# Turned rows of blocks copied by VectorE in the first pass too, with the sums over heads one place later

## The chip, the cores and the metric

The kernel runs on one core of one Trainium2 chip. The metric is the time of one execution in microseconds on the device (us); the time shown is the median of several runs of the same program. Beside it stands one execution taken with the hardware profiler, from which all rows come.

## The reference

Input is x, 4 sequences of 1024 rows of 128 numbers, in f32. It goes through a feed-forward layer at half weight, an attention layer, and the same feed-forward layer again:

```python
x = x + 0.5 * _L0_ffn_ref(_layernorm(x), ...)
x = x + _L0_attn_ref(_layernorm(x), ...)
x = x + 0.5 * _L0_ffn_ref(_layernorm(x), ...)
```

`_L0_ffn_ref` is a causal softmax attention with 16 heads of 8, a layernorm, and a mixture of 8 experts (128 to 512 to 128, gelu between), of which each row takes the two with the highest gate and adds their results, weighted. `_L0_attn_ref` is a linear attention, in which keys and queries pass through elu + 1 and the sum over the keys is taken for each row alone, over its 16 heads, and then an MLP (128 to 512 to 128):

```python
kv = jnp.einsum('bhnd,bhne->bnde', fk, v)
qkv = jnp.einsum('bhnd,bnde->bhne', fq, kv)
qk = jnp.einsum('bhnd,bnd->bhn', fq, fk.sum(axis=1))
attn = qkv / (qk[..., None] + 1e-06)
...
h = gelu(_ln(x + attn @ wo + bo) @ fc_w + fc_b)
return x + attn + (h @ proj_w + proj_b)
```

## The kernel before

The function `ffn` runs twice, as `f1` and `f2` (the first and the second pass). Each time it has an attention stage and then the stage `experts`. In the first pass `linear` is true, and `experts` carries the whole linear attention and its MLP besides, beside the expert blocks. The change touches `experts` in the first pass alone.

**Blocks.** The 4096 rows are eight quads of 512 rows (4 tiles of 128), two quads to a group, so four groups. In a group the rows are sent by GpSimd to a buffer in memory, sorted by expert (`send`, line 439), as 23 blocks of 128 rows, each block with one expert. A block b is one chain: SyncE loads weights and rows (lines 1029 and 1018); TensorE turns the rows (`turn`, line 1058) into one PSUM bank; the turned rows are copied to `xbt` (`turned_rows`); four up products (line 1066); four gelus on ScalarE (line 1185); four down products (line 1076); VectorE adds the bias (`results`, line 1317); ScalarE's queue stores the result (line 1251). The bank of the turned rows is single, so the turn of block b waits for the copy of block b - 1, and the up products of b wait for the copy of b. The down products of b wait for the result of b - 2, and the result of b for the store of b - 4.

**Steps and places.** Every engine walks the same list: steps n of `STEPS` (-2 to 11 in the first pass), each with nine places k, 0 to 8. `jobs` gives the 23 blocks of group g to the steps 2g and 2g + 1: two blocks in most places (one in places 4 and 8), down to place 3 of the second step, with the last down product in place 4 and the last store in place 5. In a place with two blocks the list reads "up b, turn b + 2, down b - 1, store b - 2, up b + 1, turn b + 3, down b, store b - 1". Each engine does its jobs of a place at the place's start; TensorE and VectorE leave the last down product and its result to the end of the place, behind all other work of it. The other work of step n belongs to three quads:

- quad n - 2 (`A`): gather of the two results of each row by GpSimd (line 1430, at the end of the step before), weighted sum on VectorE (`combine`, line 1280) in place 0, a norm `ze` in place 1, two row operations on GpSimd (lines 1451, 1453), the residual sum with its moments in place 2 (line 1350), a norm to `xn` in place 3, to `z` in place 4 (line 416), then the products for queries, keys and values in places 6 and 7, and the features `feat` in place 8.
- quad n - 3 (`BB`): GpSimd forms outer products of keys and values (line 1445, one for each tile); TensorE sums them over the heads in place 1 (tiles 0 and 1) and place 2 (tiles 2 and 3), line 1113; VectorE takes the sums over heads in `attend` (a multiply on line 1292, a reduce, an add, a reciprocal, a multiply), tiles 0 and 1 in place 1, tiles 2 and 3 in place 2; the heads are turned in place 5 (line 323) and multiplied in place 6 (line 1124), and VectorE takes that product in place 6 (line 1333).
- quad n - 4 (`C`): the MLP, with products `up` in places 0 to 2 (line 1092), `down2` in place 3 (line 1099), and VectorE's sum in place 4 (line 1394).

Steps -2, -1, 2 and 4 also hold the front of a group (`front`): turning, a product (line 1148) that VectorE takes in place 2 (line 1262), norms, and gate values from which GpSimd then sends the rows in the step after (steps -1, 0, 3 and 5). Steps 8 to 11 have no blocks.

**PSUM.** One bank holds the turned rows, two the up products, two the down products, and the other three are a ring that all other products use in the order of `ring`; each waits for the event in `EMPTIED_BY` of the product three before. For the two key-value sums that event is `weighed`, the multiply of `attend` for tile 1 and for tile 3:

```python
"kv0": ("weighed", 4, 1), "kv1": ("weighed", 4, 3)
```

**Who copies the turned rows.** Before, ScalarE does it in the first pass (line 1173, the first of the two conditions below), as one of its jobs between the gelus, and VectorE in the second (line 1311, the second condition):

```python
if kind == "turn" and linear:
    turned_rows(b)
...
if kind == "turn" and not linear:
    turned_rows(b)
```

ScalarE also takes the square root of each norm (`deviations`, line 400) at the end of a place, where it waits for VectorE's moments; for the moments of the weighted sum that is place 0.

## Time and profile before

| | |
|---|---|
| median of 3 runs | 2183.38 us (2180.88 to 2193.83) |
| the profiled execution | 2187.69 us |
| its span in the trace | 2185.9 us |
| instructions | 37423 |
| TensorE busy | 1668.3 us, 76% |
| VectorE busy | 1394.4 us, 64% |
| ScalarE busy | 1189.0 us, 54% |
| GpSimd busy | 690.4 us, 32% |
| granted TensorE clock, mean | 0.851 |

The span is the time from the first to the last instruction of the profiled execution; 1.8 us of its own time lie around it. Busy times are sums over instructions, so shares of different engines overlap. In the rows, PE is TensorE's matmul and PEld its weight load, DVE is VectorE, ACT ScalarE, POOL GpSimd and SP SyncE; times are in us unless marked ns; L1292 is line 1292 of the kernel. A bracket at the end of a timeline row gives how long the engine had been idle and what ended it. The expert stage of the first pass lies between 640 and about 1240 us, that of the second pass behind 1840 us.

### The profile page before, as it was taken

How to read it: one execution, taken by the hardware profiler on the slowest of the kernel's cores; microseconds unless marked ns; L12 is line 12 of the kernel's file. 1: busy time of each engine (PE TensorE's matmuls, PEld its weight loads, DVE VectorE, ACT ScalarE, POOL GpSimd, SP SyncE). 2: the span in 40 equal slices, each digit the busy share in tenths (PEclk: the TensorE clock that was granted, in tenths of full speed). 3: DMA queues.
4: the chain of work that ended last, by engine and by line, in shares of the span. 5: the costliest groups of instructions: out<-in, count | busy, mean ns of one | idle time of the engine just before them, and what ended most of it. 6: DMA issues, size and time to landing. Idle time of an engine off the chain costs nothing. (4 is left out here: it accounts for less than half of the span.)

```text
span 2185.9 us, 37423 instructions
## 1 busy us (share of the span) xinstructions
PE 1668.3 (76%) x11682; PEld 1023.6 (47%) x11682; DVE 1394.4 (64%) x4516; ACT 1189.0 (54%) x2877; POOL 690.4 (32%) x930
## 2 busy tenths in 40 slices
PE   3478999999858666769766449999999984976680
PEld 1223333433348665658545223333343334966680
DVE  5557888889251466776697457787788925353342
ACT  2156787877525535646532217777677762554350
POOL 1012232322262343543343012222232226244623
PEclk9579999999759778989888658898899986987895
DMA  3382212120039542636100021212202002975681
GB/s 81 58 196 40 41 24 46 18 43 1 1 100 326 165 160 79 200 93 207 42 10 1 10 43 26 43 27 31 39 16 45 1 1 100 351 228 193 226 286 33
DMA packets 132062, 198.36 MB, mean 91 GB/s; under 512 B 21106, under 2 KB 95900, under 8 KB 131868
## 3 DMA queue, kind: packets, MB, share of 16 engines
q1 hardware_dynamic: 91736, 164.35, 27.2%
q0 software_dynamic: 8192, 16.79, 2.5%
q10 hardware_dynamic: 31940, 14.85, 2.4%
q8 instruction: 95, 1.56, 0.3%
q14 instruction: 99, 0.81, 0.1%
HBM read 137.96 MB, written 33.31 MB: 78 GB/s over the span
## 5 line engine op out<-in xcount | busy, mean ns | idle before, releaser
L713 ACT ACTIVATE f_pt<-ps 128x512 f32<-128x512 f32 (+3 forms) x1536 | 658.9, 501 | 304.5 <-PE ps L666 296.3
L757 DVE CUSTOM_DVE_ANT_0 f_junk<-ps,sb_mask 128x256 bf16<-128x256 f32 (+3 forms) x1024 | 451.1, 486 | 136.8 <-PE ps L637 133.5
L666 PE MATMUL ps<-f_qt,f_ka 32*128 32x512 f32 (+3 forms) x1536 | 452.2, 457 | 34.0 <-ACT f_pt L713 31.6
L637 PE MATMUL ps<-f_ka,f_qs 32*128 32x512 f32 (+3 forms) x1536 | 354.2, 469 | 70.9 <-DMA f_ka<-f_raw 39.5
L680 PE MATMUL ps<-f_pt,f_va 128*9 128x512 f32 (+3 forms) x3072 | 349.7, 530 | 0.1
L763 DVE TENSOR_REDUCE f_partial<-ps 128x2 f32<-128x1024 f32 x256 | 309.5, 1219 | 30.6 <-PE ps L637 28.7
L666 PEld LDWEIGHTS ps<-f_qt,f_ka 32*128 32x128 f32 x1536 | 209.4, 192 | 232.8 <-ACT f_pt L713 196.1
L1185 ACT ACTIVATE f_experts_h<-ps,f_experts_wb 128x128 f32<-128x128 f32 x736 | 210.2, 375 | 188.3 <-PE ps L1066 179.5
L637 PEld LDWEIGHTS ps<-f_ka,f_qs 32*128 32x128 f32 x1536 | 153.5, 197 | 310.3 <-DVE f_partial L763 80.6
L816 POOL TENSOR_TENSOR sb_gate<-sb_cst 128x1 f32<-128x1 f32 x256 | 49.4, 193 | 680.1 <-ACT f_pt L713 680.1
L1076 PE MATMUL ps<-f_experts_wb,f_experts_h 128*128 128x128 f32 x1472 | 212.4, 291 | 29.3 <-ACT f_experts_h L1185 15.2
L1066 PE MATMUL ps<-f_experts_xbt,f_experts_wb 128*128 128x128 f32 x1472 | 218.8, 297 | 8.9 <-DMA f_experts_wb<-weights 8.7
L1076 PEld LDWEIGHTS ps<-f_experts_wb,f_experts_h 128*128 128x128 f32 x1472 | 194.5, 205 | 36.1 <-ACT f_experts_h L1185 17.8
L1066 PEld LDWEIGHTS ps<-f_experts_xbt,f_experts_wb 128*128 128x128 f32 x1472 | 200.0, 211 | 14.2 <-DMA f_experts_wb<-weights 13.3
L1430 POOL DMA_INDIRECT f_experts_yab<-rows_out,sb_place x128 | 126.8, 990 | 187.2 <-DMA rows_out<-f_experts_yb 151.3
L818 POOL TENSOR_SCALAR_AFFINE_SELECT f_pt<-f_pt 128x512 f32<-128x512 f32 x256 | 162.4, 635 | 34.1 <-issue 0.2
L439 POOL DMA_INDIRECT rows_in<-sb_o,sb_place x128 | 125.0, 977 | 59.5 <-issue 35.7
L1058 PE MATMUL ps<-sb_cst,f_experts_xb 128*128 128x128 f32 x184 | 57.0, 310 | 111.3 <-ACT f_experts_xbt L1173 61.9
L1317 DVE TENSOR_TENSOR f_experts_yb<-ps,f_experts_wb 128x128 f32<-128x128 f32 x184 | 51.4, 289 | 138.9 <-PE ps L1076 106.5
L400 ACT ACTIVATE sb_sds<-sb_ves 128x4 f32<-128x4 f32 x64 | 12.3, 203 | 177.1 <-DVE sb_ves L396 177.0
L1113 PE MATMUL ps<-f_experts_pr,sb_cst 128*128 128x144 f32 x512 | 80.7, 326 | 23.5 <-POOL f_experts_pr L1445 23.5
L1113 PEld LDWEIGHTS ps<-f_experts_pr,sb_cst 128*128 128x128 f32 x512 | 79.8, 227 | 34.8 <-issue 33.8
(170 smaller groups left out, 2050.1 us busy)
## 6 DMA issues: line engine op xcount, KB each, us to landing
f_experts_wb<-weights SPq DMA_DIRECT2D x184, 578.0 KB, 5.4
f_experts_xb<-rows_in SPq DMA_DIRECT2D x184, 64.0 KB, 5.1
rows_out<-f_experts_yb ACTq DMA_DIRECT2D x184, 64.0 KB
f_qs<-f_hi SPq DMA_DIRECT2D x256, 32.0 KB
f_ka<-f_hi SPq DMA_DIRECT2D x256, 32.0 KB
rows_in<-sb_mask SPq DMA_DIRECT2D x4, 1472.0 KB
f_xt<-sb_ft SPq DMA_DIRECT2D x8, 512.0 KB, 2.9
f_qs<-f_raw SPq DMA_DIRECT2D x128, 32.0 KB
```

The costliest lines, as they stand in the source:

```text
L637: last = nc.tensor.matmul(ps[:, c0:c0 + kk1 - kk0], qs[strip(h), g, i * P:(i + 1) * P], ka[strip(h), g, kk0:kk1], start=True, stop=True)
L666: nc.tensor.matmul(bank(bank_at(it, a), width), ka[strip(h), g, j * P:(j + 1) * P], qt[strip(h), n % 2, c0:c0 + width], start=True, stop=T ...
L680: last = nc.tensor.matmul(ps[STRIP * h:STRIP * h + VW1, col:col + width], va[:, j, g * G4 + h, :], pt[:, slot(n, (half, j)), h, 0:width], ...
L713: nc.scalar.activation(pt[:, slot(n, it.x), head_of(it, a), 0:width], bank(bank_at(it, a), width), ACT.Exp, scale=SCALE).then_inc(bank_don ...
L757: last = nc.vector.tensor_tensor_reduce(junk[:, it.du % 2, a, 0:width], ps[:, at + a * BANK:at + a * BANK + width], mask[:, BANK - width:B ...
L763: nc.vector.tensor_reduce(partial[:, i - 4, x, 2 * it.y:2 * it.y + 2], both, AX.X, ALU.max).then_inc(unit_done[it.du % 2], 1)
L818: nc.gpsimd.affine_select(out=corner, in_=corner, compare_op=ALU.is_ge, fill=0.0, base=0, pattern=[[0, G4], [1, P]], channel_multiplier=-1 ...
L1066: last = nc.tensor.matmul(ps[:, col:col + ROWS], wb[:, b % W_PLACES, c * P:(c + 1) * P], xbt[:, b % T_PLACES, :], start=True, stop=True)
L1076: last = nc.tensor.matmul(ps[:, col:col + P], h1[:, b % 2, c, j * P:(j + 1) * P], wb[:, b % W_PLACES, w_at:w_at + D], start=c == 0, stop=c ...
L1113: last = nc.tensor.matmul(ps[:, at:at + 2 * HD * VW].rearrange("p (t n) -> p t n", t=2), ident, pr1[:, 2 * i:2 * i + 2, h, :, :].rearrange ...
L1185: last = nc.scalar.activation(h1[:, b % 2, c, :], ps[:, col:col + ROWS], ACT.Gelu_apprx_tanh, bias=wb[:, at, BB1_AT + c:BB1_AT + c + 1])
L1430: nc.gpsimd.indirect_dma_start(yab[:, m % 2, t, i, :], None, rows_out[g][:, :], bass.IndirectOffsetOnAxis(ap=place[:, 4 * m + t, i:i + 1], ...
```

## The change

VectorE copies the turned rows of all blocks in both passes; ScalarE no longer copies any. VectorE does this, as its other jobs, at the start of the place. `attend` moves from places 1 and 2 to places 2 and 3, and within the place it now stands ahead of `front` and the MLP's sum, behind the work of quad n - 2.

```diff
@@ block.scalar
-                    def turned_rows(b):
-                        done(act, "x_turned", b)
-
-                        done(act, "up", (b - T_PLACES + 1) * UP_BANKS - 1)
-                        nc.scalar.activation(xbt[:, b % T_PLACES, :], bank(TURN_BANK, ROWS), ACT.Copy).then_inc(s["xt_made"], 1)
-
...
                             for kind, b in jobs[n, k]:
-                                if kind == "turn" and linear:
-                                    turned_rows(b)
                                 if kind == "up":
@@ block.vector
                             for kind, b in jobs[n, k]:
-                                if kind == "turn" and not linear:
+                                if kind == "turn":
                                     turned_rows(b)
...
+                            if linear:
+                                for m in quads_at(n, BB):
+                                    if k in (2, 3):
+                                        for t in (2 * k - 4, 2 * k - 3):
+                                            attend(m, t)
                             for m in front_at(n):
                                 front(m, k)
...
-                                for m in quads_at(n, BB):
-                                    if k in (1, 2):
-                                        for t in (2 * k - 2, 2 * k - 1):
-                                            attend(m, t)
```

TensorE's, GpSimd's and SyncE's instructions keep their order. VectorE's in step 6, places 1 and 2, before: the norm `ze` (place 1), the multiply and reduce that open the sums over heads (place 1), and, behind them, results and the residual sum (place 2).

```order
L407 TENSOR_SCALAR f_experts_ze<-f_experts_acc,sb_mvs,sb_ves 128x128 x4
L1292 TENSOR_TENSOR f_experts_pr<-f_experts_feat,ps 128x1152 [waits f1_experts_kv_summed]
L1295 TENSOR_REDUCE f_experts_res<-f_experts_pr 128x144
...
L1317 TENSOR_TENSOR f_experts_yb<-ps,f_experts_wb 128x128 [waits y_stored3,down]
L1317 TENSOR_TENSOR f_experts_yb<-ps,f_experts_wb 128x128 [waits y_stored0,down]
L1350 TENSOR_TENSOR sb_x<-sb_x,f_experts_gs 128x512 [waits shifted]
L1355 TENSOR_SCALAR sb_ves<-sb_mvs 128x4
L1292 TENSOR_TENSOR f_experts_pr<-f_experts_feat,ps 128x1152 [waits f1_experts_kv_summed]
```

The same stretch of VectorE with the change:

```order
L1303 COPY f_experts_xbt<-ps 128x128 [waits up,x_turned]
L404 RECIPROCAL sb_ves<-sb_sds 128x4 [waits dev0,gained]
L407 TENSOR_SCALAR f_experts_ze<-f_experts_acc,sb_mvs,sb_ves 128x128 x4
L1309 TENSOR_TENSOR f_experts_yb<-ps,f_experts_wb 128x128 [waits y_stored3,down]
L1303 COPY f_experts_xbt<-ps 128x128 [waits up,x_turned]
L1309 TENSOR_TENSOR f_experts_yb<-ps,f_experts_wb 128x128 [waits y_stored0,down]
L1303 COPY f_experts_xbt<-ps 128x128 [waits up,x_turned]
L1342 TENSOR_TENSOR sb_x<-sb_x,f_experts_gs 128x512 [waits shifted]
L1347 TENSOR_SCALAR sb_ves<-sb_mvs 128x4
L1284 TENSOR_TENSOR f_experts_pr<-f_experts_feat,ps 128x1152 [waits f1_experts_kv_summed]
L1287 TENSOR_REDUCE f_experts_res<-f_experts_pr 128x144
```

The sums are no longer behind `ze` but behind the residual sum and its moments, and two copies of turned rows (`xbt`), each waiting for a turn, stand ahead of the residual sum.

VectorE in step 6, places 4 and 5, before: `z`, the MLP's sum `y`, the moments of it, and results of blocks up to the output product (place 6).

```order
L416 TENSOR_SCALAR f_experts_z<-sb_x,sb_mvs,sb_ves 128x128 x4
L1394 TENSOR_TENSOR f_experts_y<-sb_xn,ps 128x512 [waits f1_experts_down2]
...
L396 TENSOR_SCALAR sb_ves<-sb_mvs 128x4
L1317 TENSOR_TENSOR f_experts_yb<-ps,f_experts_wb 128x128 [waits y_stored0,down]
L1317 TENSOR_TENSOR f_experts_yb<-ps,f_experts_wb 128x128 [waits y_stored1,down]
L1317 TENSOR_TENSOR f_experts_yb<-ps,f_experts_wb 128x128 [waits y_stored2,down]
L1317 TENSOR_TENSOR f_experts_yb<-ps,f_experts_wb 128x128 [waits y_stored3,down]
L1333 TENSOR_TENSOR sb_xn<-sb_xn,ps 128x512 [waits f1_experts_o_product]
```

The same with the change:

```order
L416 TENSOR_SCALAR f_experts_z<-sb_x,sb_mvs,sb_ves 128x128 x4
L1391 TENSOR_TENSOR f_experts_y<-sb_xn,ps 128x512 [waits f1_experts_down2]
...
L396 TENSOR_SCALAR sb_ves<-sb_mvs 128x4
L1309 TENSOR_TENSOR f_experts_yb<-ps,f_experts_wb 128x128 [waits y_stored0,down]
L1303 COPY f_experts_xbt<-ps 128x128 [waits up,x_turned]
L1309 TENSOR_TENSOR f_experts_yb<-ps,f_experts_wb 128x128 [waits y_stored1,down]
L1303 COPY f_experts_xbt<-ps 128x128 [waits up,x_turned]
L1309 TENSOR_TENSOR f_experts_yb<-ps,f_experts_wb 128x128 [waits y_stored2,down]
L1303 COPY f_experts_xbt<-ps 128x128 [waits up,x_turned]
L1309 TENSOR_TENSOR f_experts_yb<-ps,f_experts_wb 128x128 [waits y_stored3,down]
L1303 COPY f_experts_xbt<-ps 128x128 [waits up,x_turned]
```

Behind the moments a copy of turned rows, which waits for a turn (`x_turned`), now follows each result; the product of line 1333 comes behind the last of them.

## Rows read from the trace of the kernel before

**Rows 1.** Windows, steps: PE, PEld, DVE, ACT, POOL busy (x); PEclk, DMA share, GB/s.

```profile
644.00:715.60 71.60, 57.61 (x443) 55.48 (x443) 8.67 (x28) 35.87 (x129) 24.32 (x26) 0.88 0.86 302
715.60:774.30 58.70, 41.75 (x309) 39.94 (x310) 33.18 (x154) 36.24 (x100) 18.45 (x16) 0.82 0.60 183
774.30:834.10 59.80, 40.31 (x214) 36.46 (x215) 35.61 (x96) 20.90 (x50) 33.95 (x29) 0.73 0.43 136
834.10:913.60 79.50, 62.53 (x469) 56.67 (x468) 59.30 (x207) 49.40 (x117) 28.21 (x21) 0.94 0.43 135
913.60:975.50 61.90, 40.08 (x250) 34.80 (x249) 40.61 (x113) 27.35 (x53) 36.02 (x31) 0.81 0.41 131
975.50:1036.30 60.80, 53.23 (x406) 48.62 (x407) 41.05 (x122) 42.67 (x108) 21.12 (x16) 0.97 0.57 177
1036.30:1091.50 55.20, 41.25 (x245) 33.27 (x244) 38.52 (x113) 28.86 (x56) 18.70 (x15) 0.84 0.18 53
1091.50:1230.00 138.50, 84.17 (x410) 63.56 (x409) 107.00 (x265) 39.02 (x55) 41.52 (x27) 0.77 0.02 4
```

**Rows 2.** ScalarE's copy, line 1173: ns min/median/max; below, TensorE's waits (us, times).

```profile
L1173 ACT ACTIVATE f_experts_xbt<-ps x92: 266/295/357, 643.8 to 1056.6; 128x128 f32<-128x128 f32 x92
...
  PE ps L1058: 61.9, 22
```

**Rows 3.** VectorE's copy in the second pass, line 1311: ns min/median/max.

```profile
L1311 DVE COPY f_experts_xbt<-ps x92: 280/292/293, 1848.1 to 2126.4; 128x128 f32<-128x128 f32 x92
```

**Rows 4.** VectorE's idle time ahead of line 1292 (us, times).

```profile
  PE ps L1113: 60.2, 9
```

**Rows 5.** Timeline, step 6, places 0 to 2: start, us, instruction, idle before.

```profile
975.50 2.85 DVE L1280 SCALAR_TENSOR_TENSOR f_experts_acc<-f_experts_yab,sb_part,sb_o 128x128 f32<-128x128 f32 x4 [6.40 <-DMA f_experts_yab<-rows_out,sb_place]
...
981.17 0.49 DVE L1317 TENSOR_TENSOR f_experts_yb<-ps,f_experts_wb 128x128 f32<-128x128 f32 x2
...
984.27 0.30 PE L1058 MATMUL ps<-sb_cst,f_experts_xb 128*128 128x128 f32 x1 [2.39 <-ACT f_experts_xbt L1173]
...
991.07 1.36 DVE L1292 TENSOR_TENSOR f_experts_pr<-f_experts_feat,ps 128x1152 f32<-128x1152 f32 x1 [8.10 <-PE ps L1113]
...
998.85 0.68 DVE L1350 TENSOR_TENSOR sb_x<-sb_x,f_experts_gs 128x512 f32<-128x512 f32 x1
...
1001.17 1.35 DVE L1292 TENSOR_TENSOR f_experts_pr<-f_experts_feat,ps 128x1152 f32<-128x1152 f32 x1
```

**Rows 6.** Timeline, step 6, places 4 to 6.

```profile
1010.66 1.12 DVE L416 TENSOR_SCALAR f_experts_z<-sb_x,sb_mvs,sb_ves 128x128 f32<-128x128 f32 x4
...
1012.80 0.27 PE L1058 MATMUL ps<-sb_cst,f_experts_xb 128*128 128x128 f32 x1
...
1014.69 0.27 PE L1058 MATMUL ps<-sb_cst,f_experts_xb 128*128 128x128 f32 x1
...
1015.45 0.49 DVE L1317 TENSOR_TENSOR f_experts_yb<-ps,f_experts_wb 128x128 f32<-128x128 f32 x2
...
1020.95 0.69 DVE L1333 TENSOR_TENSOR sb_xn<-sb_xn,ps 128x512 f32<-128x512 f32 x1 [1.60 <-PE ps L1124]
```

**Rows 7.** Timeline, step 4, places 2 and 3.

```profile
862.45 0.69 DVE L1262 TENSOR_TENSOR sb_xn<-sb_xn,ps 128x512 f32<-128x512 f32 x1 [1.33 <-PE ps L1148]
...
872.11 5.34 PE L1099 MATMUL ps<-sb_pj_s,f_experts_h 128*128 128x128 f32 x32 [1.07 <-DVE f_experts_pr L1292]
```

**Rows 8.** Timeline, step 5, place 2.

```profile
938.62 6.59 PE L1113 MATMUL ps<-f_experts_pr,sb_cst 128*128 128x144 f32 x32 [4.06 <-POOL f_experts_pr L1445]
...
945.25 1.36 DVE L1292 TENSOR_TENSOR f_experts_pr<-f_experts_feat,ps 128x1152 f32<-128x1152 f32 x1 [3.30 <-PE ps L1113]
```

**Rows 9.** Timeline, step 8, place 1; then line 1297, ns min/median/max.

```profile
1102.92 4.38 POOL L1445 TENSOR_TENSOR f_experts_pr<-f_experts_feat,f_experts_vx 128x1152 f32<-128x1152 f32 x2
...
1103.07 2.10 DVE L1297 TENSOR_SCALAR f_experts_den<-f_experts_res 128x16 f32<-128x16 f32 x1
...
L1297 DVE TENSOR_SCALAR f_experts_den<-f_experts_res x32: 174/175/2105, 794.1 to 1208.4; 128x16 f32<-128x16 f32 x32
```

## The prediction

> **What bounds the kernel now.** I read the page first: a span of 2185.9 us with TensorE busy 76%, VectorE 64% and ScalarE 54% says only that no one engine fills it. The change touches nothing but the expert stage of the first pass, so I cut that stage at the starts of VectorE's combines, which gives a table with a row for each step [rows 1]: steps 0 and 1 together (644 to 715.6 us), then steps 2 to 7, then the tail without blocks. The reader should see that the steps 3 to 7 take 55 to 80 us each, that VectorE is busy 60 to 75% of them and TensorE 65 to 88%: neither is full, they wait for each other. Who waits is in the views of single lines. TensorE waited 61.9 us, 22 times, for ScalarE's copy of turned rows [rows 2]; VectorE waited 60.2 us, 9 times, for the key-value sums before it could take the sums over heads [rows 4]. The timeline of step 6 [rows 5, 6] shows both in place: a chain that goes through VectorE, TensorE and back, and ends in the next combine. So a microsecond counts where VectorE or its releaser is late, and the freed time of ScalarE counts only where it held the chain.
>
> I call the blocks of a group 0 to 22, and the places of a step 0 to 8.
>
> **The copies.** 92 copies leave ScalarE, where one took 295 ns [rows 2], and come to VectorE, where the same copy takes 292 ns in the second pass [rows 3]. The copy itself is a draw, 92 x 0.29 = 27 us moved from an engine with slack to the one that carries the chain. ScalarE's 27 us are worth nothing by themselves. On VectorE they cost between 0 (all in its waits) and 27 us; about 51 of them lie in steps 3 to 7, 15 us. Steps 0 and 1 have VectorE nearly empty (8.7 us busy of 71.6 [rows 1]) and TensorE doing block after block at 1.9 us each [rows 6], so there I take 0; with TensorE unchanged the bounds are 2 us either way.
>
> **What is gained in place 1.** Before, the turn of block 5 waited until ScalarE had gone through its square root, a table load and four gelus: VectorE's moments ended at 981.2, the turn began at 984.27, 2.39 us late. VectorE does the copy at once after the moments and one result, at 981.6, so the turn begins at about 982.0 and all that TensorE does behind it is 2.3 us earlier. The key-value sums then end at 988.8 instead of 991.07 [rows 5].
>
> **What is lost in place 2.** Before, VectorE took the sums over heads at 991.07, in the very moment, while TensorE did the blocks of place 2. Now it comes to the copies of place 2 first, and these need TensorE's turns, which stand behind the key-value sums: the last down product, an up product and a turn (1.9 us), a down, an up and a turn again (1.9 us), each with a copy behind it. So the residual sum starts at about 993.2, its moments take 2.3 us (998.85 to 1001.17 [rows 5]), the first pair of sums runs from 995.5 to 1002.9 (7.4 us, as before between 991.07 and the 0.4 us of results ahead of 998.85), then copies and results of place 3 (1.5 us with one hand-over), a norm (1.3), the second pair (7.4). The scaled rows z start at 1014.1, and did at 1010.66 [rows 6]: 3.4 us late, of which eight copies are 2.4. The wait of 8.1 us has not gone, it is split into pieces of 5.6, 0.7, 0.5 and 1.0.
>
> **What is lost in places 4 to 6.** This is the term that I think decides. Turn 12 needs copy 11, and copy 11 is now at the start of VectorE's place 5, behind z and the sum of the MLP. Before, turn 12 ran at 1014.69, while VectorE was still in place 4 (its results are at 1015.45 [rows 6]), and the turns of heads and z came right behind. Now VectorE ends place 4 at 1019.1, turn 12 begins at 1019.5, and everything behind it up to the output product (6.2 us before, 1014.69 to the release of VectorE at 1020.95) ends at 1025.8: 4.9 us late. Places 7 and 8 and the next place 0 add four to six copies, partly in waits: 1.2 to 1.5 us. Step 6 in sum: +6.3.
>
> **Step 4** has a front group besides. There the fourth MLP product of place 2 stands on a PSUM bank of the ring that the first pair of sums empties, and the product behind it, down2, on one that the second pair empties (it waited 1.07 us for that before [rows 7]). Worked through as step 6: the key-value sums end at 848.5, the residual sum starts at 853.8 and the first pair at 856.1; the product that frees the bank ends at 861.2, so that TensorE brings the MLP product, the second key-value sum (4.1 us) and the front product only at 867 (VectorE took it at 862.45 before [rows 7]), though the pair has ended at 863.5. Two front sums (4.5), the copies and the norm of place 3 (2.9) put the second pair at 874.4, its last product, which down2 needs, at 879.4 (872.11 before). z is 7.1 us late, the output product 8.9; with the later copies I take +10.9.
>
> **Steps 3 and 5** send rows from GpSimd, whose outer products come late: the second key-value sum begins at 938.62 after a wait of 4.06 us, and VectorE waits 3.30 us for it [rows 8]. The last result of place 2 stood behind the second pair and now stands ahead of it, behind one down product more (1.0 us), and a norm of 1.3 us, done before after the pair, still follows; with 1.2 us from the two copies ahead of GpSimd's input and less 0.9 of overlap this is +2.6 and +2.7. The steps' ends are the gathers of the next group, which follow the last result, so it is carried on (VectorE waits 6.40 us for that gather [rows 5], so nothing absorbs it). **Step 7** (blocks to place 3 only, no sending) comes out at 0: the 3 us gained in place 1 pay for place 2, and nothing waits for a turn later. **Step 2** has no sums yet: the gain at place 1 less a few copies, -1.
>
> **Tail.** In steps 8 and 9 TensorE has the key-value sums ready, and VectorE used to take the first pair without waiting. Now the residual sum stands first, and it needs GpSimd's two row operations, behind which the outer products begin at 1102.92 [rows 9]; it then runs beside these. In step 8 the small add of a pair took 2.10 us beside one, against a median of 0.175: such stalls come back under the residual's moments. +1.4 and +1.5; bounds -0.7 each (no stall comes back) and +4.
>
> A rule of the Trainium skill bears on this: SBUF — State Buffer, section "SBUF: two separate sides", says that VectorE and GpSimd share one pair of ports as a lock held for a whole instruction, for VectorE instructions with two SBUF inputs or in a two-port mode. By that rule, the trace agrees: the add of 2.10 us started 0.15 us behind an outer product; by it the tail is the +2.9 that I take, and without it the tail would be -1.4.
>
> **The sum.** 0 - 1 + 2.6 + 10.9 + 2.7 + 6.3 + 0 + 1.4 + 1.5 = +24.4 us. Against the profiled execution's 2187.69 (span 2185.9 and 1.8 around it) that is 2212.1; the median of the three runs, 2183.38, is 4.3 below the profiled one, so I say 2208. About 1% (22 us) is what a measurement of this kernel can tell from no change; my sum stands just at that edge.
>
> **Rivals.**
> A, the holds are hidden. In step 6 VectorE waits after place 4 for TensorE several more times (1.60 at 1020.95 is one [rows 6]). If the late turns fall into these, places 4 to 6 cost only their copies: step 4 is then +4, step 6 +3, with the 7 us of the other steps +14: 2197, and 2187 where the tail and the odd steps are hidden too. For it: there are such waits. Against it: they are TensorE's own lateness, and grow with it.
> B, faster, one mechanism: the sums' later place fills the waits of rows 4. If the residual sum and its moments slip into the first wait (2.3 us in each of steps 3 to 7, 11.5), the second wait goes in steps 3 and 5 (6.3), and early turns bring 2.3 to 3 us in five steps (13), less half of 15 us of copies: -24, 2159. It decides where TensorE's turns of place 2 end before VectorE comes to them. Against it: TensorE's order is the same, with the turns behind the key-value sums.
> C, slower still: TensorE idles in longer pieces and its clock falls. The granted clock was 0.94 and 0.97 in steps 4 and 6 and 0.73 to 0.84 in the steps with long waits [rows 1]. If steps 4 and 6 fall to 0.82, their 115.8 us of TensorE grow by 19, half of it on the chain: 2218 to 2227.
> D, the change does nothing that shows, as copies sit in waits everywhere: 2183.
>
> **Chances.** My forecast 0.45 (own range 2196 to 2220), A 0.25, B 0.12, C 0.13, D 0.05. Slower by over 1% takes some six tenths of the forecast, C and a little of A: 0.44; faster by over 1% most of B: 0.09; the rest 0.47. The range leaves out half of B and the far end of C: 2172 to 2230.
>
> **What would show it.** In the profile after: no wait of TensorE for ScalarE's copy, but one of TensorE for VectorE's copy of 30 to 50 us in this stage, most of it in places 4 and 5; VectorE waiting for turns (line of the copy) some 40 us; VectorE's wait at the sums down from 60 to under 20; step 6, combine to combine, 67 us instead of 60.8, step 4 about 90 instead of 79.5, step 7 still 55; the tail 3 us longer; the second pass as before. It would be wrong if step 6 keeps 61 us (A), if the sums over heads start earlier than 991 - 975.5 = 15.6 us after the combine (B), or if TensorE's clock in steps 4 and 6 falls under 0.85 (C).

## The result and the profile after

20 runs of each kernel, taken in turns on one chip: 2212.66 us with the change (median; 2194.36 to 2236.01), 2192.88 us before (2174.48 to 2209.47). The ratio is 1.0103, 95% interval 1.0072 to 1.0134: slower, by about 22 us. The ratio is taken over the executions outside a slower state, in which TensorE's granted clock is lower, so it isn't quite that of the medians. The profiled execution took 2209.62 us, its span is 2207.5 us.

The expert stage of the first pass, cut as in [rows 1] at VectorE's combines (the first row begins within 1 us of the stage's first turn), in windows of the kernel after:

```profile
655.00:724.31 69.31, 55.08 (x443) 52.36 (x443) 14.63 (x53) 29.76 (x101) 24.45 (x26) 0.89 0.88 312
724.31:781.75 57.44, 40.99 (x311) 38.39 (x312) 41.29 (x169) 33.49 (x84) 19.27 (x17) 0.89 0.60 188
781.75:842.12 60.37, 35.83 (x211) 32.12 (x210) 38.01 (x104) 18.30 (x39) 34.61 (x30) 0.76 0.42 134
842.12:939.16 97.04, 68.57 (x466) 62.64 (x465) 64.33 (x223) 46.95 (x103) 25.68 (x21) 0.83 0.37 112
939.16:1003.59 64.43, 44.97 (x257) 37.74 (x256) 42.19 (x121) 27.58 (x48) 34.62 (x31) 0.77 0.41 125
1003.59:1066.29 62.70, 54.78 (x410) 50.58 (x409) 44.56 (x138) 41.16 (x95) 20.02 (x16) 0.95 0.57 176
1066.29:1118.99 52.70, 39.06 (x239) 31.76 (x238) 39.31 (x116) 27.29 (x48) 17.67 (x15) 0.83 0.16 50
```

The second column is the step's length. The loss stands in one row: step 4 takes 97.0 us against 79.5, and TensorE's granted clock in it fell from 0.94 to 0.83, so that the same work kept it busy 68.6 us instead of 62.5. The other steps from 2 to 7 changed by 0.5 to 2.5 us each, in both directions, and by about 1 us together. (Each trace starts the stage at its own time, here 11 us later than before; the change touches nothing ahead of it, and the lengths between combines don't contain it.)

The waits of TensorE and VectorE in that stage (releaser; us, times, longest):

```profile
PE ps L1058 <- DVE f_experts_xbt L1303: 51.6, 20, 15.4
PE ps L1113 <- POOL f_experts_pr L1438: 35.5, 5, 11.2
```

```profile
DVE f_experts_xbt L1303 <- PE ps L1058: 49.1, 66, 2.4
...
DVE f_experts_pr L1284 <- PE ps L1113: 11.1, 1, 11.1
```

No wait for ScalarE's copy is left [rows 2], and VectorE's 60.2 us at the sums [rows 4] are 11.1, one wait in the tail. Where they went shows in steps 2 to 7 alone, before and after:

```profile
DVE f_experts_pr L1292 <- PE ps L1113: 49.5, 7, 9.2
...
DVE f_experts_yb L1317 <- PE ps L1076: 23.3, 13, 5.2
```

```profile
DVE f_experts_yb L1309 <- PE ps L1076: 51.2, 25, 7.3
DVE f_experts_xbt L1303 <- PE ps L1058: 31.0, 45, 1.6
```

The 49.5 us at the sums are gone; 31.0 us stand at the copies instead (the other 18.1 of the 49.1 lie in steps 0 and 1), and the waits for down products grew from 23.3 to 51.2. The wait was cut up, not removed. The timeline of step 6, places 0 to 2, then 4 to 6, which answers to [rows 5, 6]:

```profile
1003.59 2.29 DVE L1272 SCALAR_TENSOR_TENSOR f_experts_acc<-f_experts_yab,sb_part,sb_o 128x128 f32<-128x128 f32 x4
...
1009.33 0.30 PE L1058 MATMUL ps<-sb_cst,f_experts_xb 128*128 128x128 f32 x1 [0.76 <-DVE f_experts_xbt L1303]
...
1010.32 4.08 PE L1113 MATMUL ps<-f_experts_pr,sb_cst 128*128 128x144 f32 x32
...
1020.80 1.35 DVE L1284 TENSOR_TENSOR f_experts_pr<-f_experts_feat,ps 128x1152 f32<-128x1152 f32 x1
...
1038.54 1.11 DVE L416 TENSOR_SCALAR f_experts_z<-sb_x,sb_mvs,sb_ves 128x128 f32<-128x128 f32 x4
...
1043.95 0.45 PE L1058 MATMUL ps<-sb_cst,f_experts_xb 128*128 128x128 f32 x1 [3.30 <-DVE f_experts_xbt L1303]
1044.19 1.06 PE L323 MATMUL ps<-sb_cst,f_experts_os 128*128 128x128 f32 x4
...
1051.21 0.69 DVE L1325 TENSOR_TENSOR sb_xn<-sb_xn,ps 128x512 f32<-128x512 f32 x1 [0.60 <-PE ps L1124]
```

Counted from the combine, turn 5 comes at 5.7 us (8.8 before), the sums at 17.2 (15.6), z at 34.95 (35.16), turn 12 at 40.4 (39.2), the output product at 47.6 (45.45). In step 4, which answers to [rows 7]:

```profile
860.25 1.35 DVE L1284 TENSOR_TENSOR f_experts_pr<-f_experts_feat,ps 128x1152 f32<-128x1152 f32 x1
...
865.30 2.07 PE L1092 MATMUL ps<-f_experts_ht,sb_fc_s 128*128 128x512 f32 x2 [7.62 <-DVE f_experts_pr L1284]
...
873.23 0.69 DVE L1254 TENSOR_TENSOR sb_xn<-sb_xn,ps 128x512 f32<-128x512 f32 x1 [5.59 <-PE ps L1148]
...
885.57 4.70 PE L1099 MATMUL ps<-sb_pj_s,f_experts_h 128*128 128x128 f32 x22 [6.67 <-DVE f_experts_pr L1284]
...
893.01 0.27 PE L1058 MATMUL ps<-sb_cst,f_experts_xb 128*128 128x128 f32 x1
893.32 0.29 DVE L1303 COPY f_experts_xbt<-ps 128x128 f32<-128x128 f32 x1 [0.71 <-PE ps L1058]
...
893.77 5.31 DVE L416 TENSOR_SCALAR f_experts_z<-sb_x,sb_mvs,sb_ves 128x128 f32<-128x128 f32 x4
893.80 1.27 POOL L428 TENSOR_TENSOR sb_o<-sb_o,sb_rows 128x512 f32<-128x512 f32 x1 [36.89 <-PE ps L323]
...
903.39 0.45 PE L1058 MATMUL ps<-sb_cst,f_experts_xb 128*128 128x128 f32 x1 [5.55 <-DVE f_experts_xbt L1303]
903.63 1.06 PE L323 MATMUL ps<-sb_cst,f_experts_os 128*128 128x128 f32 x4
...
915.99 0.69 DVE L1325 TENSOR_TENSOR sb_xn<-sb_xn,ps 128x512 f32<-128x512 f32 x1 [0.60 <-PE ps L1124]
```

Two things stand here that the prediction's sum doesn't have. z, four instructions that take 1.11 us elsewhere, takes 5.31 us beside four operations of GpSimd (the front's scale and shift, 1.27 us each, 893.80 to 899.0). Before, z began 0.91 us ahead of the same operations and was over when they had hardly begun:

```profile
878.95 1.11 DVE L416 TENSOR_SCALAR f_experts_z<-sb_x,sb_mvs,sb_ves 128x128 f32<-128x128 f32 x4
...
879.86 1.33 POOL L428 TENSOR_TENSOR sb_o<-sb_o,sb_rows 128x512 f32<-128x512 f32 x1 [30.31 <-PE ps L323]
```

With the change the copy at 893.32 stands ahead of z and waits for the turn at 893.01. The front's turns, for which GpSimd waits, stand right behind that same turn, so z and GpSimd now start together, 0.03 us apart. And behind the wait of 5.55 us the turns of heads take 1.06 us; before they took 0.60. The same stretch, from turn 12 to the output product, in windows of before and of after:

```profile
883.70:893.00 9.30, 8.10 (x70) 7.85 (x70) 3.76 (x18) 8.04 (x21) 7.56 (x8) 1.00 0.60 189
```

```profile
903.30:916.00 12.70, 12.61 (x68) 12.62 (x69) 2.37 (x11) 6.30 (x13) 4.37 (x5) 0.59 0.64 197
```

The same work of TensorE, 8.1 us at a granted clock of 1.00 and 12.6 us at 0.59. In the tail the residual sum (line 1342) now takes 2.7 us in steps 8 and 9, beside the outer products, against 0.69 before, and waits 2.7 us each time for GpSimd's rows (the row below has step 7 too, with 1.65 us):

```profile
L1342 DVE TENSOR_TENSOR sb_x<-sb_x,f_experts_gs 128x512 f32<-128x512 f32 x3 | 7.0, 2340 | 5.4 <-POOL f_experts_gs L1446 5.4
```

### The profile page after: what moved, and what is told of

Same layout as the page of the kernel before. It is cut to its first block and busy times, and to the rows that moved or that the text cites. A ratio compares the mean times of both kernels' runs of the same rounds, so it can differ in the third digit from the quotient of the medians.

```text
span 2207.5 us, 37423 instructions
## 1 busy us (share of the span) xinstructions
PE 1664.7 (75%) x11682; PEld 1025.2 (46%) x11682; DVE 1418.9 (64%) x4608; ACT 1173.2 (53%) x2785; POOL 689.0 (31%) x930
## 5 line engine op out<-in xcount | busy, mean ns | idle before, releaser
L680 PE MATMUL ps<-f_pt,f_va 128*9 128x512 f32 (+3 forms) x3072 | 345.2, 524 | 0.1
L816 POOL TENSOR_TENSOR sb_gate<-sb_cst 128x1 f32<-128x1 f32 x256 | 49.9, 195 | 672.6 <-ACT f_pt L713 672.6
L1303 DVE COPY f_experts_xbt<-ps 128x128 f32<-128x128 f32 x184 | 53.1, 289 | 136.8 <-PE ps L1058 136.4
L1113 PE MATMUL ps<-f_experts_pr,sb_cst 128*128 128x144 f32 x512 | 75.1, 312 | 35.5 <-POOL f_experts_pr L1438 35.5
```

What stands on the lines that cost most here:

```text
L680: last = nc.tensor.matmul(ps[STRIP * h:STRIP * h + VW1, col:col + width], va[:, j, g * G4 + h, :], pt[:, slot(n, (half, j)), h, 0:width], ...
```

## The experiments

The executions of one kernel differ by 20 to 50 us, much of it outside the stage (the profiled ones started it anywhere from 643 to 668 us), so each experiment is read twice: by its ratio to the kernel before on the same chip, and by the lengths between combines in its trace. "Sum" is from the combine of quad 0 to that of quad 7 (steps 2 to 8), "tail" from the combine of quad 6, the start of step 8, to VectorE's last norm of the stage.

| kernel | ratio (95%) | step 2 | 3 | 4 | 5 | 6 | 7 | sum | tail |
|---|---|---|---|---|---|---|---|---|---|
| before | 1 | 58.6 | 59.9 | 79.4 | 61.9 | 60.8 | 55.2 | 421.4 | 145.8 |
| changed | 1.0103 (1.0072 to 1.0134) | 57.4 | 60.4 | 97.0 | 64.4 | 62.7 | 52.7 | 441.8 | 149.3 |
| changed again | 1.0099 (1.0061 to 1.0137) | 58.3 | 60.5 | 97.1 | 61.5 | 61.9 | 52.7 | 439.1 | 149.6 |
| copies alone | 1.0131 (1.0087 to 1.0175) | 58.2 | 59.4 | 95.0 | 64.0 | 69.9 | 50.5 | 443.7 | 148.2 |
| sums alone | 1.0104 (1.0057 to 1.0151) | 56.9 | 58.8 | 89.2 | 63.7 | 64.7 | 57.2 | 437.5 | 149.5 |
| shift later | 1.0142 (1.0095 to 1.0188) | 56.7 | 59.9 | 87.1 | 63.8 | 64.3 | 52.8 | 431.7 | 148.0 |
| fill ahead of an up product | 1.0154 (1.0110 to 1.0198) | 57.8 | 61.6 | 98.4 | 63.9 | 62.3 | 52.8 | 443.9 | 149.5 |
| place 1 alone | 0.9964 (0.9926 to 1.0002) | 54.3 | 60.9 | 76.8 | 62.9 | 57.5 | 51.3 | 408.9 | 145.9 |
| split at place 4 | 1.0009 (0.9976 to 1.0043) | 57.8 | 59.6 | 85.9 | 62.8 | 63.5 | 52.5 | 428.9 | 148.0 |
| spare bank | 1.0042 (1.0008 to 1.0077) | 56.6 | 59.8 | 86.4 | 64.4 | 62.7 | 52.7 | 429.8 | 149.3 |
| fill ahead of turn 12 | 1.0116 (1.0025 to 1.0206) | 58.2 | 60.5 | 92.4 | 62.7 | 61.6 | 52.7 | 435.2 | 150.0 |
| copies twice | 1.0225 (1.0147 to 1.0303) | 61.0 | 63.0 | 97.4 | 64.9 | 67.1 | 53.2 | 453.9 | 149.4 |
| places 0, 1, 7, 8 | 0.9970 (0.9934 to 1.0007) | 57.0 | 59.9 | 79.3 | 63.8 | 57.0 | 49.9 | 413.2 | 147.8 |
| place 1 and fill | 0.9951 (0.9918 to 0.9984) | 54.2 | 61.9 | 76.8 | 62.0 | 57.6 | 51.2 | 409.2 | 145.5 |

The changed kernel stands there twice, which shows how far a row can be trusted: five of its six lengths agree within 1 us, step 5 differs by 2.9.

**Copies alone.** `attend` is back in its old place, VectorE copies.

```diff
-                                    if k in (2, 3):
-                                        for t in (2 * k - 4, 2 * k - 3):
+                                    if k in (1, 2):
+                                        for t in (2 * k - 2, 2 * k - 1):
```

> VectorE copies the turned rows in the first pass, but the sums over heads stay in places 1 and 2, where they were. Theory H (the later place of the sums is what makes the copies on VectorE bearable, as copies would otherwise stand behind 7.4 us of sums): place 1 gains as in the changed kernel (in step 6 the first sums start about 11 us after the combine, 15.6 before), but TensorE then waits some 5 us for a copy behind the first pair and again behind the second, so step 6 takes 63 to 66 us and the whole is slower than the changed kernel: 2205 to 2220, ratio to before 1.010 to 1.018. Rival R (my prediction's split: copies 15 us at most, half hidden, and the later place the rest): 2180 to 2195, ratio 0.997 to 1.005. Rival B (place 1's gain is all that counts): under 0.99.

1.0131, as slow as the changed kernel or slower: as H says and against R. The gain in place 1 is there (first sums 10.5 us after the combine), and lost in the next two places, where turns wait for copies behind the pairs of sums (step 6):

```profile
1034.07 0.45 PE L1058 MATMUL ps<-sb_cst,f_experts_xb 128*128 128x128 f32 x1 [5.13 <-DVE f_experts_xbt L1303]
...
1048.97 0.45 PE L1058 MATMUL ps<-sb_cst,f_experts_xb 128*128 128x128 f32 x1 [4.30 <-DVE f_experts_xbt L1303]
```

Step 6 took 69.9 us, more than the 63 to 66 expected: the turn took 0.45 us, where one behind a short wait takes 0.30: the clock had fallen.

**Sums alone.** `attend` one place later, the copies on ScalarE (the change's hunks of the copies left out).

> The sums over heads go one place later and ahead of the front, and ScalarE copies the turned rows as before. Theory H: without the copies on VectorE nothing is gained in place 1 (turn 5 of step 6 about 8.8 us after the combine, as before, with a wait of about 2.4 us for ScalarE), z is about 3.5 us late in step 6, but turn 12 isn't held by VectorE; step 4 still has its held bank and z beside GpSimd's two row operations (5.3 us instead of 1.1): step 6 61 to 64 us, step 4 90 to 96, tail +3: ratio 1.006 to 1.011. Rival R (the copies carry the loss): ratio 0.998 to 1.003. If the two parts simply added up to the 1.010 of both, this and the copies alone would sum to about 1.010; by H they sum to more, as each part pays for the other.

1.0104: R is out again. Turn 5 of step 6 came 8.7 us after its combine, z 2.3 us later than before. Step 6 took 64.7 us and step 4 89.2, each a little outside what was expected, and z of step 4 took 1.12 us, not 5.3. I had expected GpSimd there because the sums were late; but with the copies on ScalarE no copy stands ahead of z, which began 1.03 us ahead of GpSimd (0.91 in the kernel before). It is the copy that brings the two together: in copies alone, with the sums in their old place, z took 5.30 us. The two parts add up to 1.023, and both together are 1.010; in the sums of steps they are 22.3 and 16.1 us, and both together 20.4 (17.7 in the second trace): each pays for the other, the later place of the sums for copies that would stand behind them, and the early turn for the later sums.

**Shift later.** GpSimd's scale and shift of the front's rows wait.

```diff
                             done(pool, "turned_zf", m)
+                            if linear and n == 4:
+                                done(pool, "var5", n - C)
+                            if linear and n == 2:
+                                done(pool, "norm2", n - A)
                             shift_rows(pool, m)
```

> The changed kernel, in which GpSimd's scale and shift of the front's rows (four operations of 1.27 us in steps 2 and 4) wait until VectorE has made z (step 2) or the moments of the MLP's sum (step 4). Theory H (VectorE's z stands still while GpSimd works, 5.31 us instead of 1.11, and that puts turn 12 of step 4 back and lets TensorE's clock fall): z takes 1.1 us in both steps, turn 12 of step 4 comes about 57 us after the combine instead of 61.3, TensorE's wait before it falls from 5.55 to about 1.5 us and its turns of heads take 0.6 instead of 1.06 us; step 4 takes 88 to 92 us instead of 97, and the ratio to before falls from 1.010 to 1.005 to 1.008. Rival (the 5.3 us only show that z waits for nothing that matters): step 4 stays at 96 to 98 and the ratio at 1.009 to 1.012.

```profile
887.95 1.12 DVE L416 TENSOR_SCALAR f_experts_z<-sb_x,sb_mvs,sb_ves 128x128 f32<-128x128 f32 x4
...
893.37 0.30 PE L1058 MATMUL ps<-sb_cst,f_experts_xb 128*128 128x128 f32 x1 [1.36 <-DVE f_experts_xbt L1303]
893.51 0.61 PE L323 MATMUL ps<-sb_cst,f_experts_os 128*128 128x128 f32 x4
```

In the trace z took 1.12 us, turn 12 came at 56.7, the wait was 1.36, the turns of heads 0.61, all as expected, and the step took 87.1 us instead of 97, a little under the 88 to 92. The ratio, 1.0142, is above what either theory gave and doesn't show the 10 us; six runs of it scatter over 27 us. That the step is 10 us shorter is shown; that the kernel is, is not shown by this run. (The spare bank below has the same edit and one more, and 1.0042 where the changed kernel beside it has 1.0099.)

**Fill ahead of an up product.** TensorE does work that nobody uses at the start of place 5.

```diff
+                            if linear and n in (4, 6) and k == 5:
+                                at = bank_of("turn_o", n - BB)
+                                for _ in range(6):
+                                    nc.tensor.matmul(bank(at), ident, h2[:, 0, :], start=True, stop=True)
```

> The changed kernel, in which TensorE does six products of 128x512 (about 3.1 us, results overwritten) in steps 4 and 6 at the start of place 5, where it waits 5.55 and 3.30 us for VectorE's copy. Theory clock (the clock falls to half because the engine stood still, and the work behind the wait then takes longer): the turns of heads behind it take 0.60 us instead of 1.06, the first block behind them 1.06 per product group instead of 1.06 to 1.9, the output product comes 2 to 3 us earlier after the copy in step 4 (12.6 us from turn to its addition now) and about 1 us in step 6 (6.5 to 7.3 now), the ratio goes from 1.010 to about 1.008. Rival (clock falls for another reason): the same 1.06 us turns, no gain, and up to 1 us lost where the fill ends after the copy.

I had put it wrongly: TensorE's wait comes behind an up product of place 5 and not ahead of it, and six such products take 7.1 us, not 3.1. The fill ended well after the copy, so turn 12 of step 4 came 6.6 us later than in the changed kernel. Yet the turns of heads took 0.60 us, the stretch to the output product ran at 1.00, and step 4 was only 1.4 us longer, step 6 0.4 shorter. 14 us of useless work cost 1 us. The ratio, 1.0154, shows no gain; 1.008 was expected.

**Fill ahead of turn 12**, the same put right: three products in step 4, two in step 6.

```diff
+                                if linear and (kind, b) == ("turn", *turns) and k == 5 and n in (4, 6):
+                                    at = bank_of("turn_o", n - BB)
+                                    for _ in range(3 if n == 4 else 2):
+                                        nc.tensor.matmul(bank(at), ident, h2[:, 0, :], start=True, stop=True)
```

> The changed kernel with products of 128x512 whose results are overwritten, right ahead of turn 12 (the last turn of place 5) in steps 4 (three products, 3.6 us) and 6 (two, 2.4 us), where TensorE waits 5.55 and 3.30 us for VectorE's copy. The fill before stood ahead of an up product and was twice as long. Theory clock (standing still lets the clock fall, and the work behind it pays): the stretch from turn 12 of step 4 to the taking of the output product, 12.6 us at a granted 0.59, takes 9 to 10 us at 0.9 or more, the turns of heads 0.60 us, step 4 is 2 to 4 us shorter than the 97.0 of the changed kernel and step 6 0.3 to 1 shorter than 62.7. Rival (the clock in that stretch was set by something else, as by the long wait of 6.67 us in place 3): stretch still 12 to 13 us, steps unchanged.

```profile
894.09 4.54 PE L1089 MATMUL ps<-f_experts_h,sb_cst 128*128 128x512 f32 x6 [1.89 <-DVE f_experts_y L1396]
898.47 0.27 PE L1058 MATMUL ps<-sb_cst,f_experts_xb 128*128 128x128 f32 x1
898.57 0.60 PE L323 MATMUL ps<-sb_cst,f_experts_os 128*128 128x128 f32 x4
```

```profile
898.40:906.10 7.70, 7.70 (x69) 7.63 (x68) 2.23 (x9) 5.63 (x12) 3.78 (x4) 1.00 0.89 268
```

The stretch takes 7.7 us at 1.00 instead of 12.7 at 0.59, and step 4 92.4 us instead of 97.0. z took 5.30 us here too, and turn 12 came 62.1 us after the combine, 61.3 in the changed kernel, as the fill ended last: the gain is all behind the turn. The other traces say the same of step 4: with a wait of 5.5 us ahead of turn 12 the stretch ran at 0.59 in three of them (changed, changed again, copies alone) and at 0.61 in copies twice, with 5.9 us, and at 1.00 in both with a fill. So what TensorE does in that wait decides how fast the work behind it runs. The rival, that the long wait of place 3 had set it, falls, as that wait of 6.67 us was there too.

In step 6 nothing is shown. Its 61.6 us can't be told from the 62.7 and 61.9 of the changed kernel, and that kernel ran the same stretch at two clocks, at 0.80 behind a wait of 3.30 us and, in its second trace, at 1.00 behind one of 3.32:

```profile
1043.86:1051.22 7.36, 7.27 (x52) 7.29 (x53) 1.61 (x7) 3.47 (x10) 0.00 (x0) 0.80 0.80 248
...
1040.31:1046.32 6.01, 5.92 (x52) 5.94 (x53) 1.61 (x7) 3.36 (x10) 0.00 (x0) 1.00 0.77 232
```

Behind the same wait shift later ran it at 0.66. The ratio's interval is too wide for 5 us.

**The changed kernel again**, beside the next three.

> The changed kernel itself once more, so that the three runs beside it have it on the same chip. Both theories: ratio to before 1.007 to 1.014; from the combine of quad 0 to that of quad 7, 440 to 444 us (441.8 and, before, 421.4).

1.0099; sum 439.1, 0.9 us under the range.

**Place 1 alone.** The kernel before, with one condition changed on each engine:

```diff
-                                if kind == "turn" and linear:
+                                if kind == "turn" and linear and k != 1:
                                     turned_rows(b)
...
-                                if kind == "turn" and not linear:
+                                if kind == "turn" and not (linear and k != 1):
                                     turned_rows(b)
```

> The kernel before, in which VectorE copies the turned rows in place 1 of each step alone and ScalarE all others; the sums over heads stay in places 1 and 2. Theory H (in place 1 ScalarE is late behind its square root and a table load, and TensorE's clock falls over that wait; in the other places VectorE's copies stand behind long sums): turn 5 of step 6 about 5.8 us after the combine instead of 8.8, the key-value sums in 4.1 instead of 5.1 us, the first sums over heads about 11 us after the combine instead of 15.6; steps 4, 6 and 7 are 2 to 5 us shorter each, steps 3 and 5 0 to 2: 408 to 416 us from the combine of quad 0 to that of quad 7 (421.4 before), ratio 0.992 to 0.998. Rival (GpSimd's outer products or the gathers then end last, so the gain goes into waits): 419 to 423 us, ratio 0.998 to 1.002.

```profile
979.11 0.30 PE L1058 MATMUL ps<-sb_cst,f_experts_xb 128*128 128x128 f32 x1
...
980.11 4.08 PE L1113 MATMUL ps<-f_experts_pr,sb_cst 128*128 128x144 f32 x32
...
984.23 1.36 DVE L1292 TENSOR_TENSOR f_experts_pr<-f_experts_feat,ps 128x1152 f32<-128x1152 f32 x1 [3.21 <-PE ps L1113]
```

(Combine at 972.96.) Before, the same sum had taken 5.06 us:

```profile
985.97 5.06 PE L1113 MATMUL ps<-f_experts_pr,sb_cst 128*128 128x144 f32 x32
```

First sums 11.3 us after the combine instead of 15.6: 2.6 us from the earlier turn, the rest from a clock that didn't fall, as the sum takes 4.08 us. Steps 2, 4, 6 and 7 are 2.7 to 4.4 us shorter each, 3 and 5 1 us longer, the sum 12.5 us shorter; the ratio of 0.9964 fits with that, though its interval reaches 1. This is the change's one gain, without its losses.

**Split at place 4.** The changed kernel, with ScalarE copying in places 4 to 8.

```diff
+                                if kind == "turn" and linear and k >= 4:
+                                    turned_rows(b)
...
-                                if kind == "turn":
+                                if kind == "turn" and not (linear and k >= 4):
                                     turned_rows(b)
```

> The changed kernel (sums one place later), but with ScalarE copying in places 4 to 8 and VectorE in places 0 to 3 alone. Theory H (the holds of turns 11 and 12 behind z and the MLP's sum are worth 1.2 us in a plain step, and far more where z is stretched): step 6 60 to 62 us instead of 62.7, step 4 88 to 92 instead of 97 (z still takes 5.3 us beside GpSimd), the whole stage between combines 428 to 436 us, ratio to before 1.003 to 1.007. Rival (places 4 to 8 cost nothing, the loss is in places 2 and 3): 440 to 444 us, ratio within 0.002 of the changed kernel.

Step 4 fell to 85.9 and the ratio to 1.0009, but step 6 stayed at 63.5, against the theory. z of step 4 took 1.12 us: with ScalarE copying in place 4, no copy stands ahead of z, and it began 1.03 us ahead of GpSimd. The 11 us are those of z and the clock again. In step 6 turn 12 did come 3.3 us earlier (37.1 us after the combine, 40.4 in the changed kernel). But behind it a down product then waited for VectorE's result, which stands behind z and the MLP's sum just as the copy does:

```profile
1025.28 1.13 PE L1076 MATMUL ps<-f_experts_wb,f_experts_h 128*128 128x128 f32 x8 [2.23 <-DVE f_experts_yb L1317]
```

That product began at 40.5 us, as in the kernel before (40.4; 42.3 in the changed kernel), so the hold is worth 1.9 us up to there. Behind the new wait the stretch ran at 0.83, and the output product came at 47.1 all the same, against 47.6 and 46.8 in the two traces of the changed kernel.

**Spare bank.** Shift later, and an unused entry in the ring, so that the MLP product and the second key-value sum of step 4 don't wait for the first pair.

```diff
+                        if (n, k) == (4, 2):
+                            ring.append(("spare", n - BB))
...
+                          "spare": ("weighed", 4, 1),
```

> The changed kernel with GpSimd's scale and shift later (as in the run before with that edit: step 4 took 87.1 us) and one unused entry in the ring of banks ahead of the fourth MLP product of step 4, so that this product and the second key-value sum no longer wait for the first pair of sums, and the front product does in their place. Theory H (the held bank is what puts z back 6.5 us in step 4): TensorE doesn't wait for a multiply of the sums ahead of that MLP product, VectorE takes the front product 4 to 5 us earlier (about 26 us after the combine instead of 31), z comes 46 to 48 us after the combine instead of 51.4, and step 4 takes 81 to 84 us. Rival (the copies and the order on VectorE alone do it): z 50 to 52 us after the combine, step 4 86 to 88.

```profile
878.44 3.11 PE L1151 MATMUL ps<-sb_w_o_s,sb_otf 128*128 128x128 f32 x13 [2.93 <-DVE f_experts_pr L1287]
...
901.99 1.12 DVE L416 TENSOR_SCALAR f_experts_z<-sb_x,sb_mvs,sb_ves 128x128 f32<-128x128 f32 x4
```

```profile
907.40:918.40 11.00, 10.99 (x68) 10.96 (x69) 2.32 (x11) 6.20 (x13) 9.37 (x9) 0.69 0.70 217
```

Both half right. The front product (L1151) is now the one that waits for the pair, and VectorE took it 25.4 us after the combine instead of 31.1. z came 46.8 us after the combine (855.15) instead of 51.3, so the held bank was worth 4.5 of z's lateness. But the step took 86.4 us: the stretch behind turn 12 ran at 0.69 (11.0 us instead of 7.8), which took back 3.2 of the 4.5.

**Copies twice.** The changed kernel with each copy made two times, the second releasing TensorE.

```diff
                         done(dve, "up", (b - T_PLACES + 1) * UP_BANKS - 1)
+                        if linear:
+                            nc.vector.tensor_copy(xbt[:, b % T_PLACES, :], bank(TURN_BANK, ROWS))
+                            dve.drain()
```

> The changed kernel, in which VectorE makes each of the first pass's 92 copies twice and releases TensorE after the second: 0.3 us more for each. Theory H (a copy costs its time about half the time on the path, as in my prediction; in steps 0 and 1 nothing): the 51 copies of steps 3 to 7 add 15 us of VectorE's work, of which 7 to 13 show, most where a hand-over follows at once (two a place); steps 3 to 7 together 7 to 15 us longer than the changed kernel's 337. Rival (copies sit in waits, only the order counts): 0 to 4 us. Rival 2 (each second copy also starts a longer wait of TensorE and its clock falls): 18 us and more.

Steps 3 to 7: 345.7 us against 337.2, +8.5 (+12.0 against the second trace of the changed kernel); step 2 +3.5 more. A copy more took VectorE 0.35 us, so the 51 are 18 us, and about half of that shows, as H says, to within the 3.5 us by which two traces of one kernel differ here. It doesn't fall evenly: steps 4, 5 and 7 +0.5 each, steps 2, 3 and 6 +2.7 to 4.4.

**Places 0, 1, 7 and 8** on VectorE (the condition of place 1 alone with `k not in (0, 1, 7, 8)`).

> The kernel before, in which VectorE copies the turned rows in places 0, 1, 7 and 8, and ScalarE in places 2 to 6; sums over heads in places 1 and 2. Theory H (VectorE should copy where it waits at a place's start and ScalarE is late: places 0 and 1; in 7 and 8 ScalarE has an exponential with its table load between its jobs and TensorE waited 1.8 us for it in step 6): at or below the kernel with place 1 alone, 402 to 409 us from the combine of quad 0 to that of quad 7 (408.9 there, 421.4 before), ratio to before 0.990 to 0.997. Rival (in places 7 and 8 the copies stand behind features and norms and cost what they do in the changed kernel): 409 to 416 us, ratio 0.996 to 1.001.

413.2: the rival. Steps 2 and 4 lose 2.7 and 2.5 again, step 7 gains 1.4. By ratio it can't be told from place 1 alone.

**Place 1 and fill.**

```diff
+                                        if i and n in (3, 5, 8, 9):
+                                            for _ in range({3: 6, 5: 4, 8: 4, 9: 3}[n]):
+                                                nc.tensor.matmul(bank(at // BANK), ident, fc_s[:, 0:4 * P], start=True, stop=True)
                                         done(pe, "outer", m * 4 + 2 * i + 1)
```

> The kernel in which VectorE copies in place 1 alone (408.9 us from the combine of quad 0 to that of quad 7), and besides products of 128x512 whose results are overwritten, ahead of the second key-value sum in steps 3 (six), 5 (four), 8 (four) and 9 (three), where TensorE waits 11.3, 7.9, 7.7 and 6.1 us for GpSimd's outer product and then takes 7.2, 5 to 6, 5.9 and 6.6 us for a sum that takes 4.1 at the full clock. Theory clock: with the waits filled for 3.5 to 7 us each, these four sums take 4.1 to 4.8 us, which VectorE gets back as it waits for each: steps 3 and 5 are 1 to 3 us shorter, the tail 3 to 5, the whole 5 to 10 us below place 1 alone: ratio to before 0.989 to 0.995. Rival (the fill ends too late, or the clock falls in the rest of the wait all the same): sums 5.5 to 7 us as before, ratio 0.995 to 1.000.

```profile
794.21 7.22 PE L1116 MATMUL ps<-f_experts_pr,sb_cst 128*128 128x144 f32 x32 [6.08 <-POOL f_experts_pr L1448]
```

The fill did little: with 6.1 us of the wait left behind it the sum takes 7.2 us, as without; in steps 5, 8 and 9, with 4.9, 2.8 and 3.4 us left, 5.9, 5.7 and 5.9, against 6.6, 5.9 and 6.6 in place 1 alone. The rival holds. The sum of steps (409.2) is that of place 1 alone. The ratio, 0.9951, makes this the one kernel of the study whose interval lies under 1; by the lengths of the steps, the edit that works in it is place 1.

## Why the prediction came out

Its total held: 2208 against 2212.66, and +24.4 us worked out against a ratio that makes 22.5 (the median of the kernel before had meanwhile moved from 2183.38 to 2192.88). Its split didn't. Step 4 was put 6.7 us too low and step 6 4.4 us too high, for two things that the sum doesn't have: what TensorE's clock does behind a wait that is made or removed, and, in step 4, z beside GpSimd.

- **Steps 0, 1** (0) and **2** (-1): -1.2 in step 2. Steps 0 and 1 ran 70.0 us against 72.4, but between 70.1 and 73.5 in all other kernels too.
- **Place 1** (+2.3 gained): mis-sized, 4.8 gained in step 6 up to the end of the sum. Turn 5 came 3.0 earlier, 0.6 of them because VectorE's combine and moments were over sooner, and the products behind it ran at the full clock, the sum in 4.08 us where it had taken 5.06 behind a wait of 2.39 ([rows 5]).
- **Place 2 of step 6** (z +3.4): z -0.2, as place 1 had paid for it; the first pair began 17.2 us after the combine, not 20.0 (995.5 less 975.5).
- **Places 4 to 6** (turn 12 and output product 4.9 late): turn 12 1.2 late, output product 2.2, of which 1.0 lies behind the turn, with the turns of heads and z at 1.06 us each instead of 0.60. The hold itself was as worked out: 5.4 us from z to turn 12 (1014.1 to 1019.5 in the prediction), 4.0 before, with a wait of TensorE of 3.30 us. But of the 4.9 us, 3.4 were a late z, and z wasn't late. The split at place 4 took the hold away and didn't shorten the step, as its wait moved to a result. This was the term that I thought decided; it doesn't. Step 6: +1.9, and +1.1 in the second trace, not +6.3.
- **Step 4** (+10.9): mis-sized, +17.6. z was 6.8 late, predicted 7.1, but partly by luck: the first pair of sums began 18.1 us after the combine, not 22.0 (place 1 again), and TensorE was slower than worked out behind its two waits for the sums. From the release of the MLP product (865.30) to the front product it took 7.9 us, not 5.8, with a key-value sum of 5.13 us instead of 4.1, and from the last product of the second pair to z it took 8.2, not 6.6. The held bank is 4.5 of the 6.8, shown by the spare bank. Then come 4.8 us up to turn 12, 4.2 of them from z beside GpSimd, and 3.4 up to the output product, from the clock (the prediction has 1.8 for both). Shift later removes z's 4.2 and the clock's 3.4 and leaves +7.7. What failed is that z, an instruction that the change moves, was priced as if alone. The rule of the Trainium skill that the prediction used for the tail (SBUF — State Buffer, "SBUF: two separate sides") bears on z just as well, and the trace agrees, 5.31 us for four instructions beside 5.2 us of GpSimd. In all six traces in which VectorE copies in place 4 and GpSimd's operations are where they were, z took 4.9 to 5.3 us in step 4; in the six in which ScalarE copies there, 1.1.
- **Steps 3 and 5** (+2.6, +2.7): +0.5 and +2.5; in the second trace +0.6 and -0.4, so both were put too high, or at best one was right. **Step 7** (0): -2.5, in the direction of the larger gain in place 1.
- **Tail** (+2.9): +3.5, with the residual sum, stretched from 0.69 to 2.7 us, and its wait for GpSimd's rows as foretold. With the sums late the tail takes 148.0 to 150.0 us in nine traces, and 145.5 to 147.8 in four of the five with the sums in their old place; but the copies alone, the fifth, take 148.2, so not all of it is the sums, and what else isn't settled.
- **Signs.** VectorE's waits for turns (about 40 foretold, 49.1) and TensorE's for copies (30 to 50, 51.6) fit in size, not in place: in place 5 stand 5.55 and 3.30 us, but 15.44 stand across the end of step 1 (14.42 before, for ScalarE's copy) and 4.2, 4.0 and 3.7 at the ends of steps 4, 2 and 3; and 18.1 us of VectorE's stand in steps 0 and 1.
- **Rivals.** C came true in half: step 4 fell to 0.83, under its bound of 0.85, step 6 kept 0.95. A came true for step 6, where its late turns were to be hidden: 62.7 and 61.9 us, even less than its +3, near the 61 us by which I meant to know it; for step 4 it failed, as nothing was hidden there. B failed: VectorE's waits at the sums did go, but the sums in step 6 began 17.2 us after the combine, later than 15.6, and TensorE's lateness came back at the down products. D is out by the interval.

The sum of terms was made with durations at the clock of before, while the change moved waits, and with them the clock, and with VectorE's durations as they are without a neighbour. That some terms erred high and others low is why the total held; it is luck and no merit of the working.

What stays open: in the spare bank and in shift later TensorE waited the same 6.67 and 1.36 us ahead of turn 12, and ran the stretch behind at 0.69 and at 1.00; and in step 6 the changed kernel itself, behind the same wait, ran it at 0.80 and at 1.00. So the length of the last wait doesn't decide it alone. What makes the difference I didn't find.

## What to carry to other kernels

Move a copy to another engine only in the places where the first engine is late and the second is idle: the 16 copies of place 1 alone brought 12 us in the stage, and with the other 76 and the later sums that they need the stage was 30 us longer than that. Before moving an instruction, list what every other engine does at its new time, and ask whether it now waits for the same event as a neighbour: z and GpSimd, tied to one turn, cost 4.2 us here, the held turn in the same place 1.4. And add to each wait that a change makes or removes what TensorE's clock does to the work behind it.

## What the hardware showed that I had not expected

- The same 68 or 69 products took 12.6 us of TensorE at a granted 0.59 behind a wait of 5.5 us, in three traces, and 7.7 us at 1.00 when useless products filled 4.5 us of it. Four sums behind fills that left 2.8 to 6.1 us of a wait took 5.7 to 7.2 us, where the same sum without a wait takes 4.08.
- One kernel, in one place and behind one wait (3.30 and 3.32 us), ran its products at a granted 0.80 in one execution and at 1.00 in another: 7.3 and 5.9 us.
- Four VectorE instructions of 0.35 us, SBUF to SBUF in f32, took 5.31 us beside four of GpSimd of 1.27 us back to back, about one of its own for each. That was so where GpSimd started 0.03 us behind them; where it had started 0.34 us ahead of them (copies twice) they took 4.93, and where they started 0.91 us or more ahead of it, 1.12.
